# A new order of work on all engines: the q and k product moves between the gate product and the v product

### What is the reference?

```python
def quant(x):                 # blocks of 16 along the last dim
    scale = max(max|xb| / 6, 1e-12)
    return GRID[searchsorted(MID, |xb| / scale)] * sign(xb) * scale

xn = layernorm(x)
q, k, v = l2norm(xn @ Wq.T), l2norm(xn @ Wk.T), xn @ Wv.T       # per head, 16 heads
p = softmax(q @ k.T + alibi, keys i-127 .. i)
s = (p @ v) @ Wo.T
h = silu(quant(xn) @ quant(w_gate).T) * (quant(xn) @ quant(w_up).T)   # 704 wide
g = silu(quant(h) @ quant(w_down).T)
out = x + s * g
```

### What was edited?

No operation is added, removed or altered; the lists of TensorE, VectorE, ScalarE and GpSimd are put into another order, in the first turns, in the loop and in the last turns. The loop's parts are shown; the first and last turns are reordered in the same manner, and GpSimd's first lines of turn 4 are moved with the loop.

```diff
 # TensorE, for t in range(4, 31)
                 up_mm_last(t - 2)
                 scores(t - 1, 3)
+                wo_mm(t - 4)
                 down_mm(t - 3, 0, 4)
+                back(t - 3)
                 down_mm(t - 3, 4, FT)
-                wo_mm(t - 4)
+                gate_mm(t - 1)
                 qk_mm(t + 1)
-                back(t - 3)
-                gate_mm(t - 1)
                 v_mm(t + 1)
 # VectorE, for t in range(4, 31)
+                up_h(t - 3)
                 grid_h(t - 3)
                 values(t)
+                squares(t)
+                amax_x(t + 1)
                 if exists(t + 3):
                     ln_stats(t + 3)
                 up_x(t)
-                if exists(t + 3):
-                    ln_moments(t + 3)
-                amax_x(t + 1)
                 grid_x(t)
                 wide_x(t + 1)
+                rscale_x(t + 1)
                 lo_x(t + 1)
                 lo_h(t - 3)
                 lo_tail(t - 3)
+                if exists(t + 3):
+                    ln_moments(t + 3)
                 unit(t)
-                rscale_x(t + 1)
                 hidden(t - 2)
-                norm_x(t + 1)
+                gated(t - 4)
                 lo_qk(t)
                 amax_h(t - 2)
                 wide_h(t - 2)
-                gated(t - 4)
                 rscale_h(t - 2)
                 norm_h(t - 2)
                 denom(t - 3)
-                squares(t + 1)
+                norm_x(t + 1)
                 attend(t - 3)
-                up_h(t - 2)
 # ScalarE, for t in range(4, 31)
                 exp(t - 1, 3)
                 down_silu(t - 3)
-                square(t + 1)
                 square_h(t - 2)
                 square_x(t + 1)
                 silu(t - 1)
+                square(t + 1)
                 exp(t, 0)
 # GpSimd, for t in range(4, 31)
-                x_norm(t + 1)
-                scale_x(t)
+                mask_own(t - 2, 3)
                 if exists(t + 2):
                     ln_parts(t + 2)
                 mask_prev(t - 2, 3)
-                if t >= 5:
-                    add_x(t - 5)
+                q_h(t - 3)
                 floor_ss(t)
-                q_h(t - 3)
                 root(t)
+                q_x(t)
                 mask_own(t - 1, 0)
+                if exists(t + 2):
+                    x_norm(t + 2)
                 mask_own(t - 1, 1)
+                scale_x(t + 1)
                 mask_prev(t - 1, 0)
-                q_x(t)
                 mask_own(t - 1, 2)
+                add_x(t - 4)
                 mask_prev(t - 1, 1)
-                mask_own(t - 1, 3)
+                scale_h(t - 2)
                 mask_prev(t - 1, 2)
-                scale_h(t - 2)
```

More of the change, by code:

```diff
@@ L603, in tensor_program @@
             qk_mm(0)
+            v_mm(0)
+            tr_x(1)
             tr_wgu(0)
-            tr_x(1)
-            v_mm(0)
             sub_wgu(0)
             qk_mm(1)
+            tr_wgu(1)
+            tr_x(2)
             scores(0, 0)
-            tr_x(2)
+            sub_wgu(1)
+            v_mm(1)
+            tr_wgu(2)
             scores(0, 1)
-            v_mm(1)
-            tr_wgu(1)
-            tr_wgu(2)
+            tr_wgu(3)
+            sub_wgu(2)
+            sub_wgu(3)
+            tr_wgu(4)
             scores(0, 2)
[L616 to L620, removed]
+            tr_wgu(5)
             sub_wgu(4)
-            tr_wgu(5)
-            scores(0, 3)
             sub_wgu(5)
             qk_mm(2)
+            up_mm(0)
+            scores(0, 3)
             gate_mm(0)
-            up_mm(0)
+            v_mm(2)
             scores(1, 0)
-            v_mm(2)
             up_mm_last(0)
+            tr_wd(0)
             scores(1, 1)
             tr_x(3)
-            tr_wd(0)
             tr_wd(1)
-            scores(1, 2)
             sub_wd(0)
-            scores(1, 3)
             sub_wd(1)
             tr_wd(2)
+            scores(1, 2)
             gate_mm(1)
+            scores(1, 3)
             qk_mm(3)
             up_mm(1)
-            v_mm(3)
             up_mm_last(1)
             scores(2, 0)
+            v_mm(3)
             tr_h(0)
+            scores(2, 1)
             tr_x(4)
-            scores(2, 1)
+            scores(2, 2)
             pv(0)
-            scores(2, 2)
+            scores(2, 3)
+            down_mm(0, 0, 4)
             tr_tail(0)
-            down_mm(0, 0, 4)
-            scores(2, 3)
+            qk_mm(4)
+            down_mm(0, 4, FT)
             back(0)
-            down_mm(0, 4, FT)
-            qk_mm(4)
             gate_mm(2)
@@ L669, in tensor_program @@
                 scores(t - 1, 3)
+                wo_mm(t - 4)
                 down_mm(t - 3, 0, 4)
+                back(t - 3)
                 down_mm(t - 3, 4, FT)
-                wo_mm(t - 4)
+                gate_mm(t - 1)
                 qk_mm(t + 1)
-                back(t - 3)
-                gate_mm(t - 1)
                 v_mm(t + 1)
+            tr_x(TILES)
             scores(TILES - 2, 0)
-            tr_x(TILES)
             pv(TILES - 4)
             scores(TILES - 2, 1)
+            tr_h(TILES - 4)
             up_mm(TILES - 3)
             scores(TILES - 2, 2)
-            tr_h(TILES - 4)
             tr_tail(TILES - 4)
@@ L688, in tensor_program @@
             wo_mm(TILES - 5)
+            down_mm(TILES - 4, 4, FT)
             back(TILES - 4)
-            down_mm(TILES - 4, 4, FT)
             gate_mm(TILES - 2)
@@ L693, in tensor_program @@
             scores(TILES - 1, 0)
+            up_mm(TILES - 2)
+            scores(TILES - 1, 1)
             tr_x(TILES + 1)
-            up_mm(TILES - 2)
+            tr_tail(TILES - 3)
             tr_h(TILES - 3)
-            scores(TILES - 1, 1)
+            scores(TILES - 1, 2)
             up_mm_last(TILES - 2)
-            tr_tail(TILES - 3)
-            scores(TILES - 1, 2)
-            down_mm(TILES - 3, 0, 4)
+            back(TILES - 3)
             scores(TILES - 1, 3)
             wo_mm(TILES - 4)
-            back(TILES - 3)
+            down_mm(TILES - 3, 0, 4)
+            up_mm(TILES - 1)
             down_mm(TILES - 3, 4, FT)
-            up_mm(TILES - 1)
             gate_mm(TILES - 1)
@@ L713, in tensor_program @@
             back(TILES - 2)
+            pv(TILES - 1)
             wo_mm(TILES - 3)
-            pv(TILES - 1)
             down_mm(TILES - 2, 4, FT)
+            back(TILES - 1)
             tr_h(TILES - 1)
-            back(TILES - 1)
             tr_tail(TILES - 1)
@@ L1014, in vector_program @@
             ln_stats(2)
+            ln_moments(2)
             scales_w(0)
-            ln_moments(2)
             ln_stats(3)
@@ L1021, in vector_program @@
             wide_x(0)
+            rscale_x(0)
             lo_wproj(0)
+            norm_x(0)
             lo_wproj(1)
-            rscale_x(0)
+            scales_w(1)
             round_w(0)
-            norm_x(0)
             squares(0)
-            scales_w(1)
-            lo_x(1)
             scales_w(2)
             root(0)
+            norm_w(2)
+            unit(0)
             ln_moments(3)
-            unit(0)
+            amax_x(1)
+            round_w(2)
+            lo_qk(0)
+            ln_stats(4)
@@ L1034, in vector_program @@
             up_x(0)
-            norm_w(2)
+            norm_w(4)
+            lo_x(1)
             grid_x(0)
[L1037 to L1040, removed]
+            round_w(4)
             squares(1)
             values(0)
-            round_w(4)
-            amax_x(1)
-            scales_w(WD_SCALES)
             root(1)
-            norm_w(7)
-            lo_x(2)
-            unit(1)
             wide_x(1)
-            norm_w(6)
             ln_moments(4)
@@ L1053, in vector_program @@
             rscale_x(1)
+            unit(1)
             values(1)
+            norm_x(1)
+            scales_w(WD_SCALES)
+            up_x(1)
+            norm_w(6)
+            lo_x(2)
             lo_qk(1)
-            norm_x(1)
+            norm_w(7)
+            round_w(6)
             round_w(7)
-            up_x(1)
-            round_w(6)
             grid_x(1)
             squares(2)
+            values(2)
+            ln_stats(5)
             amax_x(2)
-            ln_stats(5)
+            hidden(0)
@@ L1064, in vector_program @@
             wide_x(2)
-            values(2)
             rscale_x(2)
-            hidden(0)
             norm_x(2)
+            ln_moments(5)
             amax_h(0)
-            lo_wo()
+            unit(2)
             wide_h(0)
-            unit(2)
+            rscale_h(0)
             lo_x(3)
-            rscale_h(0)
             norm_h(0)
-            ln_moments(5)
-            amax_x(3)
             lo_qk(2)
-            up_h(0)
             up_x(2)
             grid_x(2)
-            wide_x(3)
+            amax_x(3)
@@ L1083, in vector_program @@
+            up_h(0)
             grid_h(0)
             lo_wd(2)
+            ln_stats(6)
             squares(3)
+            hidden(1)
```

(212 more changed lines are left out.)

### Where does the old version spend its time?

How to read it: one execution, slowest core, us unless ns; L and a number is a source line. 1 busy time by engine, 2 the same in 40 slices (tenths; PEclk the granted TensorE clock), 3 DMA queues, 4 the chain that set the end, 5 groups by cost and what they waited for, 6 DMA issues and landing times.

```text
span 513.3 us, 14045 instructions
## 1 busy us (share of the span) xinstructions
PE 474.9 (93%) x4990; PEld 408.3 (80%) x4990; DVE 445.5 (87%) x865; ACT 406.2 (79%) x584; POOL 414.7 (81%) x929
## 2 busy tenths in 40 slices
PE   0578899999999999999999999999999999999997
PEld 0457678888888888888888888888888888888876
DVE  4899987888898888888898888888899888886685
ACT  2368898888888888888877888888888888887852
POOL 6572889888988888888897888888898888888551
PEclk9999999999999999999999999999999999999999
DMA  8221121222222221222222221122222221122100
GB/s 295 84 42 43 41 13 42 53 73 74 73 64 58 47 64 30 56 63 63 64 64 61 54 52 43 42 54 52 52 55 51 43 52 38 28 52 52 43 22 32
DMA packets 78277, 29.35 MB, mean 57 GB/s; under 512 B 67713, under 2 KB 77697, under 8 KB 78209
## 3 DMA queue, kind: packets, MB, share of 16 engines
q1 hardware_dynamic: 77920, 28.39, 22.1%
q10 hardware_dynamic: 288, 0.08, 0.1%
HBM read 7.49 MB, written 4.19 MB: 23 GB/s over the span
## 4 chain that ended last, share of the span: by engine, by line
POOL 66%; issue 19%; PE 7%; DVE 6%; POOLq 1%; ACT 0%; DVEq 0%
POOL probs L1503 13%; POOL probs L1510 9%; POOL h_q L1540 8%; POOL y L1546 4%; POOL xq L1522 4%; POOL xn L1600 3%; POOL h_scale L1530 2%; POOL newton L1576 2%; POOL rsq L1578 2%; POOL newton L1582 2%; POOL rsq L1571 2%; POOL newton L1588 2%; POOL rsq L1584 2%; PE gt L545 2%; POOL ss L1558 2%
## 5 line engine op out<-in xcount | busy, mean ns | idle before, releaser
L1318 ACT ACTIVATE probs<-scores 128x1024 f32<-128x1024 f32 (+1 forms) x101 | 101.8, 1008 | 4.4 <-PE scores L499 3.0
L1503 POOL TENSOR_SCALAR_AFFINE_SELECT probs<-probs 128x512 f32<-128x512 f32 x128 | 84.4, 670 | 3.4 <-ACT probs L1318 3.1
L1510 POOL TENSOR_SCALAR_AFFINE_SELECT probs<-probs 128x512 f32<-128x512 f32 x120 | 75.8, 632 | 0.1
L592 PE MATMUL bank_b<-probs,vals 128*32 128x128 f32 x1952 | 59.7, 274 | 0.2 <-DVE vals L928 0.2
L592 PEld LDWEIGHTS bank_b<-probs,vals 128*32 128x32 f32 x1952 | 51.4, 110 | 6.6 <-issue 5.7
L781 DVE TENSOR_TENSOR xT_lo<-gt,xT_hi 128x512 fp32r<-128x512 f32 (+1 forms) x34 | 22.4, 658 | 37.2 <-ACT xT_hi L1196 37.2
L1196 ACT ACTIVATE qk_stack<-bank_q 128x512 f16<-128x512 f32 x64 | 34.9, 596 | 20.2 <-DVE bank_q L907 20.2
L545 PE MATMUL gt<-wdn_hi,hT_hi 128*128 128x256 f32 x160 | 48.9, 305 | 0.9 <-DVE hT_lo L833 0.9
L545 PE MATMUL gt<-wdn_hi,hT_lo 128*128 128x256 f32 x160 | 45.1, 282 | 0.0
L545 PE MATMUL gt<-wdn_lo,hT_hi 128*128 128x256 f32 x160 | 45.0, 281 | 0.0
L348 PE MATMUL gt<-wgu_hi,xT_hi 128*128 128x352 f32 x128 | 43.7, 342 | 1.1 <-ACT wdn_lo L1196 1.1
(11 more groups left out here) (219 smaller groups left out, 1671.3 us busy)
## 6 DMA issues: line engine op xcount, KB each, us to landing
out<-y SPq DMA_DIRECT2D x32, 128.0 KB, 1.7
x_all<-x SPq DMA_DIRECT2D x20, 128.0 KB, 2.1
x_all<-x SPq DMA_DIRECT2D x3, 512.0 KB, 4.0
x_all<-wproj SPq DMA_DIRECT2D x1, 768.0 KB, 7.0
dn_raw<-wd SPq DMA_DIRECT2D x1, 704.0 KB, 8.7
probs<-wg SPq DMA_DIRECT2D x1, 640.0 KB, 5.3
probs<-wu SPq DMA_DIRECT2D x1, 640.0 KB, 7.5
qk_slots<-qk_stack SPq DMA_TRANSPOSE x32, 3.7
```

What stands on the lines that cost most here:

```text
L592: done = e.matmul(pv_bank(i)[32 * n:32 * n + 32, grp * P:(grp + 1) * P], va, pr, start=part == 0, stop=part == 1 or final(i))
L1318: e.activation(probs[j % P_BUFS][:, grp, :, side(j), :], score_banks(j, grp)[:, :, :, side(j), :].rearrange("p b e h q -> p (b e) h q"), A ...
L1503: e.affine_select(out=own, in_=own, compare_op=ALU.is_ge, fill=0.0, base=0, pattern=[[0, GRP], [-1, P]], channel_multiplier=1).then_inc(s_ ...
L1510: e.affine_select(out=part, in_=part, compare_op=ALU.is_gt, fill=0.0, base=0, pattern=[[0, GRP], [1, P]], channel_multiplier=-1).then_inc( ...
```

### What were the times without the change?

| | before |
|---|---|
| time, median of 3 runs | 514.57 us |
| the profiled execution, its own time | 515.23 us |
| its span in the profile | 513.3 us |
| PE busy | 474.9 us (93%) |
| DVE busy | 445.5 us (87%) |
| POOL busy | 414.7 us (81%) |
| ACT busy | 406.2 us (79%) |
| granted TensorE clock | 1.0 throughout |
| chain that ended last | POOL 66%, issue 19%, PE 7%, DVE 6% |

### What happened to the run time?

New time over old: 0.9866, so faster.

| | before | after |
|---|---|---|
| time, median | 514.54 us (4 runs, 514.49 to 514.58) | 508.19 us (4 runs, 507.21 to 509.01) |
| ratio after to before, 95% interval | | 0.9866 [0.9851, 0.9882] |
| the profiled execution, its own time and its span | 515.23 us, 513.3 us | 508.99 us, 507.1 us |
| regular turn (26 turns, by the start of the product of probabilities and values) | 14.40 us | 14.13 us |
| PE, DVE, ACT, POOL busy | 474.9, 445.5, 406.2, 414.7 us | 471.6, 429.2, 402.6, 415.7 us |

The kernel is 6.3 us (1.3%) faster. The start of the product of probabilities and values marks the turn. In turn 4 it starts at 80.54 us before and 82.23 us after, in turn 30 at 454.84 and 449.56 us. So the first turns take 1.7 us more, the 26 regular turns 374.30 - 367.33 = 7.0 us less, and what follows 58.5 - 57.5 = 0.9 us less; together 6.2 us, the difference of the spans.

A forecast was written before the change was run, and what follows sets the result against it. TensorE was taken to bound the 27 regular turns, losing one wait for the SiLU; 27 x 0.27 us = 7.3 us less, about half a microsecond taken back, so 514.57 - 7 = 507.6 us, range 504 to 513 us.

The forecast's parts named there:

- The size: Regular turns of the loop: 27 turns at 0.27 us, 7.3 us less, forecast as 514.57 - 7 = 507.6 us.
- a change of operation: TensorE, v product to transposes of x: a usual change costs about 0.2 us, leaving the wait worth 0.23 to 0.3 us.
- the small new wait: TensorE, transposes of the tail on the copy of the attention sums: small new waits take back about half a microsecond.
- The SiLU in time: ScalarE: the SiLU should start about 0.80 us earlier and end 0.6 us or so before TensorE wants the bank.
- What it loses is one wait: TensorE, the fullest engine, loses only the transposes of x waiting for the gate product's SiLU: 24 times, 5.5 us.
- The other engines can follow: GpSimd has 0.36 us a turn; on VectorE the sum of squares, about 0.6 us, moves into an existing gap.
- The other side: Late squares and reciprocal root on GpSimd make the q and k chain set the turn: 520 us; slower, chance 0.11.
- GpSimd's 0.36 us as the bound: GpSimd loses 8.8 us in 21 waits for the grid of h; 0.36 us a turn bounds the possible gain.
- as nothing either way: The first and last turns, outside the regular loop, were counted as neither gain nor loss.

### Why was the prediction right, and which of its steps were off?

**The main cause.** In the kernel before, TensorE works through the turn with one stand: from one group of transposes of x to the next (209.16 to 223.57 us, 14.41 us) it stops only for the SiLU of the gate product, 0.23 us. The gain is the exchange of the gate product and the q and k product in the regular turns, which takes this wait away, in company of some moves on the other engines that let it work. With the exchange taken back and all else new, the kernel took 514.73 us against 508.19 us, the turn was 14.40 us again, and TensorE waited for the SiLU as before (5.5 us in 24 waits). With the exchange and six moves of other operations, and GpSimd's masks and adds, the first and the last turns left old, the turn was 14.12 us, as short as the 14.13 us of the whole change. The turn of before was 14.40 us; 26 of them make 7.0 us.

**The size: right.** The forecast was 27 turns at 0.27 us, 7.3 us less. Measured were 7.0 us over 26 turns, 0.268 us each, and 508.19 us for the kernel where 507.6 us was forecast. Two of its terms were off and cancelled, and that is luck. The start of the transposes of x moved by 0.51 - 0.12 = 0.39 us, more than the 0.23 to 0.3 us forecast: the 0.2 us that the forecast kept for a change of operation went too, as they now follow the last matmul of the v product by 0.12 us. And the small new wait, the transposes of the tail of h on ScalarE's copy of the attention sums, costs more than the half microsecond in all that was allowed: they start 0.68 us after the transposes of h, where it was 0.55 us, 0.13 us a turn or 3.4 us in 26 turns. In one turn the copy ended at 212.32 us and they started at 212.47 us; that they waited for it is read from this and from the kernel's semaphores, as the profile names no releaser there.

**The SiLU in time: right, with more room than forecast.** It was to end some 0.6 us before TensorE wants the bank. In one turn after the change it ran from 220.78 to 221.53 us, and the transposes of x started at 222.65 us, 1.1 us later.

**"What it loses is one wait": right.** Two runs bear on it. With the exchange taken back, VectorE and GpSimd had their new lists and the turn was still 14.40 us, with the same wait. With the transposes of x moved 0.6 us later in the kernel before, the wait vanished and the time stayed, 515.09 us against 515.10 us. That looks like a second ring of equal length: SiLU, exponentials, high part of x, then VectorE's list without a gap to the grid of h, the second group of scores, and on to the next gate product, 28.75 us for two turns, 14.38 us each. But the moved transposes had themselves become part of that ring. In the kernel before, the second scores came 0.58 us after the grid of h that they need, where they followed it by 0.05 us in that run; without this room the ring takes an estimated 14.15 us a turn. The chain of before, 66% GpSimd, is no sign of another limit either: in one turn GpSimd stood 0.33 us for the grid of h, and the chain counted 0.29 us of this as "issue" and went on along GpSimd.

**"The other engines can follow": true only with their new lists.** The prediction saw that the sum of squares moves into VectorE's gap, and treated it as a convenience. It is a condition. With the exchange alone and the other lists old the kernel took 586.75 us (turn 17.05 us): VectorE stood 2.96 us a turn for the later squares, with the attention output and the rounding of h behind them. With the sum of squares and GpSimd's floor of the squares moved it was 526.09 us; with the output product ahead of the down product and its gating earlier, 515.77 us (turn 14.27 us); with the normalising product of x behind the denominators and its reciprocal earlier, 510.81 us (turn 14.12 us). With all new and only GpSimd's list old it was 552.46 us.

**The other side.** The way to a slower kernel named in the prediction, a late root because the squares reach GpSimd later, is real with GpSimd's old list, and larger than the 0.2 us a turn and 520 us put on it: the turn was 15.24 - 14.13 = 1.1 us longer. In the kernel after the change it does not occur: its waits from 100 to 450 us have no row of GpSimd waiting for the sum of squares. There GpSimd does the product of h ahead of the floor.

**GpSimd's 0.36 us as the bound: not contradicted.** After the change it waits twice for the grid of h where it waited 21 times; the turn fell by 0.27 us.

**The first and last turns "as nothing either way": near in sum, not in parts.** In the profiles turn 4 begins 1.7 us later and the end after turn 30 is 0.9 us shorter. Most of the 1.7 us goes with TensorE's clock and not with the order: with the exchange taken back, the kernel has the same new first turns, its profile had a granted clock of 1.0 through them, and turn 4 began at 80.76 us, 0.2 us later than before the change. With the first turns of before and all else new the kernel took 506.77 us against 508.19 us, in runs at 0.999 to 1.0. Of the four runs after the change the two at a mean granted clock of 0.983 took 508.99 and 509.01 us, those at 0.986 and 1.0 took 507.21 and 507.38 us. At a like clock the new first turns thus cost some 0.6 us (507.38 against 506.77 us), in runs of different sessions, in which the medians of the kernel before were 514.54 and 514.77 us.

### What carries over to other kernels?

In a software pipeline where all engines are nearly full, follow each engine's gapless stretches from release to release round the whole loop, also over two turns, and compare the length of the next ring with the turn before a gain is counted on. Do it again for every edit, also for one that is only a test: an operation that is moved to take a wait away can fall into another ring and fill its room, as the transposes of x did. And when an operation moves later on one engine, list what depends on it on the others and look at what stands behind those in their lists: an engine that works its list in order holds everything behind a wait, and the price here (72 us) was over ten times the gain.

### What did the runs show of the hardware?

An operation of VectorE took nearly three times its length beside one of GpSimd. VectorE's addition to the scaled x, a step of its rounding, ran 1.15 us in the kernel before and 0.41 us after (medians), on equal data. Line L769 on VectorE, in the kernel before and then after (count: shortest, median, longest in ns, first and last start):

```profile
L769 DVE SCALAR_TENSOR_TENSOR xq<-x_square,xq x32: 415/1146/1482, 25.8 to 469.4; 128x256 f32<-128x256 bf16 x32
```

```profile
L769 DVE SCALAR_TENSOR_TENSOR xq<-x_square,xq x32: 361/408/743, 28.7 to 464.0; 128x256 f32<-128x256 bf16 x32
```

In the turn of before at 210 us it starts at 210.11 us and ends at 211.26 us, 0.3 us after GpSimd's product of h, which runs from 209.59 to 210.97 us; after the change it starts at 210.57 us, when that product is over (208.89 to 210.27 us). Both inputs of the addition lie in SBUF. The Trainium skill says of this, in "SBUF — State Buffer", section "Who interferes with whom", that a VectorE instruction with two SBUF inputs contends with a GpSimd instruction that reads SBUF, because its second input comes through a read interface that the two share. By that rule the addition waits out the product; the trace agrees, with 1.15 us beside it and 0.41 us clear of it. Over the 32 tiles this is the largest change in VectorE's busy time, which is 16.3 us less after the change, but it did not make the gain: with the exchange taken back the addition was as short (0.41 us) and the kernel took 514.73 us.

The granted clock of TensorE in the first turns is not fixed by the order alone. TensorE's busy time, granted clock, DMA share and GB/s in stretches of 4 us (start:end, length, busy and count), in the kernel after the change:

```profile
20.00:24.00 4.00, 0.88 (x6) 0.91 0.00 0
24.00:28.00 4.00, 1.60 (x8) 0.50 0.01 2
28.00:32.00 4.00, 1.77 (x4) 0.50 0.58 131
32.00:36.00 4.00, 3.39 (x24) 0.81 0.01 2
```

0.50 is the lower of its two levels, 1.2 GHz; it came in a part of the first turns in which TensorE was mostly idle (busy 0.88 us of the 4 us from 20 us on). The kernel with the exchange taken back has the same order in these turns and kept 1.0 in its profile. The kernel with the exchange and four moves (515.77 us), whose first turns are the old ones but for one operation of VectorE, fell to 0.50 as well. The price is read from the runs of the kernel before in another session: its two runs at a mean of 0.982 took 516.5 and 516.6 us, those at 1.0 took 514.8 to 515.4 us, about 1.5 us less.
